# The last key tile of each half of an attention mix: one float32 product in place of three split products

## The chip, the cores and the metric

The kernel runs on the 8 NeuronCores of one Trainium2 chip. All cores run the same program on their own share of the rows and don't exchange anything. The metric is the device time in microseconds (us) of the slowest core. The profile is of one execution, on its slowest core.

## What is computed

Two rows of 1024 tokens with 256 features go through a half-step feed-forward block, an attention block and a second half-step feed-forward block, each behind a layer norm. The part that the change touches is the attention:

```python
q = (resid_pre @ Wq.T).reshape(b, s, H, DH)          # 16 heads of 128
k = (resid_pre @ Wk.T).reshape(b, s, H, DH)
v = (resid_pre @ Wv.T).reshape(b, s, H, DH)
scores = jnp.einsum('bqhd,bkhd->bhqk', q, k) / math.sqrt(DH)
scores = jnp.clip(scores, -1024.0, 1024.0) + _alibi_mask(H, s, s)[None]   # causal
attn = jax.nn.softmax(scores.astype(jnp.float32), axis=-1)
z = jnp.einsum('bhqk,bkhd->bqhd', attn, v)
out = jnp.einsum('bqhd,ohd->bqo', z, Wo.reshape(d, H, DH))
```

Everything is float32, with an accuracy to match.

## The kernel before

**Split products.** A float32 operand is kept as two parts in a shorter format (F32R): the rounded value, HI, and the remainder, LO. `mm3` (lines 66 to 70) multiplies two such operands with three TensorE products into the same bank: HI by HI, HI by LO, LO by HI. ScalarE (ACT) writes HI by a copy that rounds, VectorE (DVE) or GpSimd (POOL) writes LO as the difference. A few products of the first stage are made otherwise, on unsplit float32 operands with one call of `matmul` (`raw_item`, lines 1025 to 1049; the folding of the down weights, line 1120).

**The work of one core.** A core owns 256 of the 1024 tokens of a row as queries, 32 of each of the 8 blocks of 128 tokens. The heads are taken in four quads of four heads. A unit `u` is a quad and a block `g` of queries (32 queries by 4 heads, 128 rows); there are 32 units. For each unit PE makes the scores (`scores`), DVE clips them and adds the bias, ACT takes the exponential, POOL multiplies by one over the row sum (`norm`), PE transposes the probabilities by tiles of 128 keys (`turn`, line 978), ACT rounds the result into `p_t` (line 1269) and DVE writes the remainder (line 1431). For units with g of 4 and more the transposes come in two parts of up to four tiles, each part in one bank.

**The mix.** `mix(quad, half, c)` (lines 982 to 994) multiplies the layer-normed tokens, held in `value`, with the transposed probabilities of four units at once: half 0 has g = 0 to 3, half 1 has g = 4 to 7, and c is one of two chunks of 128 features. There are 4 x 2 x 2 = 16 mixes. Since the attention is causal, the last four key tiles of a half have 512, 384, 256 and 128 columns. The last key tile, of 128 columns, belongs to the last unit of the half alone (g = 3 or g = 7). The result goes through ACT (line 1277) and DVE (line 1439) into `mixed`, which is multiplied by the value weights later.

**The order.** `schedule()` lists all steps in one order, written out by hand, and each engine takes from that list the steps in which it has a part, in order. Each engine's queue is in order; semaphores join them. A unit's turn comes three units after its scores (`LAG`), and the mixes of a quad lie between the scores of the next. Bank 2 and bank 3 take the transposes in turn, banks 4 and 5 the mixes. `value` is filled in two steps of four tiles: ACT writes HI from `y2` (line 1307), POOL writes LO (line 904). `y2` is overwritten by the layer norm of the second half of the tokens (`ln2_apply` 2 and 3).

Of the kernel before, what the change touches and what calls it, by code (L numbers as in the profile page):

```python
# [29 lines left out]
P = 128  # L30
# [4 lines left out]
DC = D // P  # L35
# [57 lines left out]
def schedule():  # L93
# [123 lines left out]
    add("norm", 0)  # L217
    add("exp", 1)
    add("finish", 1, 0)
    add("ln2_stats", 2)  # L220
# [413 lines left out]
def build(nc, x, ug, dn, vecs, ws_dp, wq, wk, wv, wo, c_ident, c_had, c_bias, out):  # L634
    spill = nc.dram_tensor("w_dn_spill", [P, 2 * JC * D], F32).ap()
    whole = ExitStack()
    with whole:
# [8 lines left out]
        w_ug = sb("w_ug", [P, 2, JC, 2, DC, P], F32R)  # L646
        keys = sb("keys", [P, 2, DC, S], F32R)
        value = sb("value", [P, 2, KT, D], F32R)
        bias = sb("bias", [P, S])
# [40 lines left out]
        with ExitStack() as attention:  # L690
            fb = lambda n, shape, dt=F32: attention.enter_context(nc.sbuf_tensor(n, shape, dt))
            p_t = fb("p_t", [P, 2, (KT + 1) * 512], F32R)
            mixed = fb("mixed", [P, 2, DC, QT * 512], F32R)
            z_t = fb("z_t", [P, 2, 2, Q], F32R)
# [24 lines left out]
        t_done, t_hi, t_lo = sem("turned_done"), sem("turned_hi"), sem("turned_lo")  # L719
        mix_done, mix_hi, mix_lo = sem("mix_done"), sem("mix_hi"), sem("mix_lo")  # L720
        near_set, next_set = sem("near_bias_set"), sem("next_bias_set")
        proj_done, last_proj_done, r_done = sem("proj_done"), sem("last_proj_done"), sem("residual_done")
# [60 lines left out]
        def turned_place(u, n, w):  # L783

            g = u % KT
            if g < HG:
                first_col = 512 * (KT - 1 - g)  # L790
                return p_t[:, w, first_col:first_col + 640 * (g + 1)]\
                    .rearrange("p (i c) -> p i c", c=640)[:, :, 512:640]
            tiles = turn_parts(g)[n]
            return p_t[:, w, tiles[0] * 512:(tiles[-1] + 1) * 512]\
                .rearrange("p (i c) -> p i c", c=512)[:, :, g % HG * P:(g % HG + 1) * P]

        def turn_bank(k):
# [93 lines left out]
        def _(pool):  # L891
            nc.gpsimd.memset(minus_half[:, :], -0.5).then_inc(halves_set, 1)
            pool.wait_ge(halves_set, 1)
            for kind, *a in SCHEDULE:
# [7 lines left out]
                elif kind == "value":  # L902
                    pool.wait_ge(v_hi, a[0] + 1)
                    nc.gpsimd.tensor_tensor(group_of(value[:, LO, :, :], a[0]), y2[:, :, :],
                                            group_of(value[:, HI, :, :], a[0]).bitcast(F32), ALU.subtract)\
                        .then_inc(v_lo, 1)
                elif kind == "weight":
# [27 lines left out]
        def _(pe):  # L935
# [46 lines left out]
            def mix(quad, half, c):  # L982
                m = MIXES.index((quad, half, c))
                bank_is_free(("mix", quad, half, c))
                pe.wait_ge(v_lo, half + 1)
                pe.wait_ge(t_lo, through(TURNS, lambda e: e[0] == quad * KT + HG * half + HG - 1))
                tiles = HG * (half + 1)
                for t in range(tiles):
                    first = max(0, t - HG * half) * P
                    at = 512 * (KT - t) if half == 0 else 512 * t + first  # L990
                    last = mm3(nc, bank[4 + c][:, first:512],
                               [value[:, w, t, c * P:(c + 1) * P] for w in (HI, LO)],
                               [p_t[:, w, at:at + 512 - first] for w in (HI, LO)], t == 0, t == tiles - 1)
                last.then_inc(mix_done, 1)
# [196 lines left out]
        def _(act):  # L1191
# [67 lines left out]
            def turned_hi(u):  # L1259
                quad, g = divmod(u, KT)  # L1260
                if quad > 0 and g % HG == 0:
                    act.wait_ge(mix_done, MIXES.index((quad - 1, g // HG, DC - 1)) + 1)
                if u == HG:
                    act.wait_ge(own_in, 16 * KT)
                for n in range(len(turn_parts(g))):
                    k = TURNS.index((u, n))
                    cols = len(turn_parts(g)[n]) * P
                    act.wait_ge(t_done, k + 1)
                    nc.scalar.activation(turned_place(u, n, HI), turn_bank(k)[:, 0:cols]  # L1269
                                         .rearrange("p (t q) -> p t q", q=P), ACT.Copy).then_inc(t_hi, 1)  # L1270

# [8 lines left out]
            for kind, *a in SCHEDULE:  # L1280
# [24 lines left out]
                elif kind == "value":  # L1305
                    act.wait_ge(ln2.y_done, 2 * (a[0] + 1))
                    nc.scalar.activation(group_of(value[:, HI, :, :], a[0]), y2[:, :, :], ACT.Copy)\
                        .then_inc(v_hi, 1)
# [22 lines left out]
        def _(dve):  # L1331
# [93 lines left out]
            def turned_lo(u):  # L1425
                g = u % KT
                for n in range(len(turn_parts(g))):
                    k = TURNS.index((u, n))
                    cols = len(turn_parts(g)[n]) * P
                    dve.wait_ge(t_hi, k + 1)  # L1430
                    nc.vector.tensor_tensor(turned_place(u, n, LO), turn_bank(k)[:, 0:cols]  # L1431
                                            .rearrange("p (t q) -> p t q", q=P),
                                            turned_place(u, n, HI).bitcast(F32), ALU.subtract)\
                        .then_inc(t_lo, 1)
# [27 lines left out]
            for kind, *a in SCHEDULE:  # L1462
# [138 lines left out]
```

## Time and profile before

| | |
|---|---|
| Time, median of 2 runs | 298.85 us (297.08 and 300.62) |
| Profiled execution: its time | 298.84 us |
| Profiled execution: span of its slowest core (first to last instruction) | 297.0 us |
| Spans of the 8 cores | 293.7 to 297.0 us |
| PE, DVE, ACT, POOL busy | 95%, 63%, 48%, 26% of the span |

PE is TensorE's matmuls, PEld its weight loads, which run beside them. A matmul record lasts from its start to a modelled end and overlaps the next one, so the distance between the starts of two instructions tells what the first one costs in a dense row of them. A pair in brackets at the end of a timeline row is idle time ahead of the instruction and what ended it. The granted clock is the share of the full 2.4 GHz that TensorE got.

### The profile page before, as it was taken

The numbers are of one execution on the slowest core, as the hardware profiler recorded it, in microseconds if no ns is written. First come the engines' busy times: TensorE is split into PE (matmuls) and PEld (weight loads), VectorE is DVE, ScalarE is ACT, GpSimd is POOL, SyncE is SP. The second block draws the span as 40 slices with busy tenths as digits, with TensorE's granted clock in tenths as the row PEclk, the third lists the DMA queues.
The fourth block names the chain that finished last, engine by engine and source line by source line (L and its number), as shares of the span: only waits on it lengthen the run. The fifth ranks groups of instructions, "written<-read, shape, count | busy, mean of one in ns | idle before, by whom it ended". The sixth has DMA issues, their size and how long they took to land.

```text
span 297.0 us, 4782 instructions; the slowest of 8 cores (293.7 to 297.0 us)
## 1 busy us (share of the span) xinstructions
PE 283.0 (95%) x1767; PEld 250.0 (84%) x1767; DVE 187.9 (63%) x451; ACT 141.8 (48%) x291; POOL 78.3 (26%) x85
## 2 busy tenths in 40 slices
PE   8699999999999859999999999999989999999996
PEld 3688789788889649999889899899978999887996
DVE  2799986774436856888547678456784576326443
ACT  2565433346334374777435655325664266122341
POOL 1400000016001239364157621017473161001000
PEclk9799999999999999999999999999999999999999
DMA  6950002961100004121023200002282000000001
GB/s 159 309 207 0 1 1 88 267 195 38 35 2 0 19 0 113 43 96 36 2 71 107 74 35 2 0 0 68 70 325 71 0 3 0 0 2 0 2 0 35
DMA packets 8182, 18.40 MB, mean 62 GB/s; under 512 B 1120, under 2 KB 2016, under 8 KB 7776
## 3 DMA queue, kind: packets, MB, share of 16 engines
q1 hardware_dynamic: 7728, 17.96, 19.3%
q10 hardware_dynamic: 432, 0.14, 0.4%
q8 instruction: 14, 0.23, 0.3%
q14 instruction: 8, 0.07, 0.1%
HBM read 15.48 MB, written 2.36 MB: 60 GB/s over the span
## 4 chain that ended last, share of the span: by engine, by line
PE 85%; DVE 8%; ACT 2%; DMA 2%; issue 1%; POOL 0%; POOLq 0%; SPq 0%; DVEq 0%; ACTq 0%
PE bank L68 25%; PE bank L70 24%; PE bank L69 24%; PE bank L978 5%; PE bank L559 2%; DMA xs<-in_x 2%; PE bank L1120 1%; PE bank L496 1%; DVE p_t L1431 1%; PE bank L1040 1%; DVE y L483 1%; DVE ln_stats L461 1%; PE bank L1046 1%; DVE prob L1418 1%; ACT signed L505 0%
## 5 line engine op out<-in xcount | busy, mean ns | idle before, releaser
L916 POOL TENSOR_SCALAR prob<-prob,inv_sum 128x128 f32<-128x128 f32 (+7 forms) x32 | 24.0, 750 | 88.3 <-DVE inv_sum L1516 88.2
L910 POOL TENSOR_TENSOR w_split<-w_raw,w_split 128x512 fp32r<-128x512 f32 x28 | 35.9, 1293 | 24.8 <-ACT w_split L1233 24.8
L68 PE MATMUL bank<-ffn_y_t,w_ug 128*128 128x512 f32 (+1 forms) x100 | 35.8, 358 | 0.1
L68 PE MATMUL bank<-p_t,value 128*128 128x512 f32 (+1 forms) x96 | 33.4, 348 | 1.9 <-DVE p_t L1431 1.8
L70 PE MATMUL bank<-ffn_y_t,w_ug 128*128 128x512 f32 (+1 forms) x100 | 34.9, 349 | 0.0
L69 PE MATMUL bank<-ffn_y_t,w_ug 128*128 128x512 f32 (+1 forms) x100 | 34.9, 349 | 0.0
L1439 DVE TENSOR_TENSOR mixed<-bank,mixed 128x512 fp32r<-128x512 f32 x16 | 11.1, 692 | 36.4 <-ACT mixed L1277 36.4
L68 PE MATMUL bank<-keys,q_abs 128*128 128x512 f32 (+3 forms) x96 | 33.4, 348 | 0.0
L69 PE MATMUL bank<-p_t,value 128*128 128x512 f32 (+1 forms) x96 | 33.2, 346 | 0.0
L70 PE MATMUL bank<-p_t,value 128*128 128x512 f32 (+1 forms) x96 | 33.2, 346 | 0.0
L70 PE MATMUL bank<-keys,q_abs 128*128 128x512 f32 (+3 forms) x96 | 32.9, 343 | 0.0
L69 PE MATMUL bank<-keys,q_abs 128*128 128x512 f32 (+3 forms) x96 | 32.8, 342 | 0.0
L1269 ACT ACTIVATE p_t<-bank 128x512 fp32r<-128x512 f32 (+3 forms) x48 | 21.7, 490 | 20.1 <-PE bank L978 20.1
L1256 ACT ACTIVATE prob<-prob,minus_max 128x128 f32<-128x128 f32 (+7 forms) x32 | 24.7, 773 | 10.0 <-DVE minus_max L1418 9.7
L475 POOL TENSOR_TENSOR ln_rstd<-ln_var,minus_half 128x2 f32<-128x2 f32 (+1 forms) x10 | 7.1, 712 | 76.6 <-DVE ln_var L468 76.6
L1431 DVE TENSOR_TENSOR p_t<-bank,p_t 128x512 fp32r<-128x512 f32 (+3 forms) x48 | 25.0, 551 | 2.8 <-ACT p_t L1269 2.8
L1401 DVE TENSOR_SCALAR bank<-bank 128x512 f32<-128x512 f32 (+3 forms) x48 | 25.9, 555 | 1.4 <-PE bank L70 1.1
L604 DVE SCALAR_TENSOR_TENSOR ffn_hid<-bank,vec,ffn_silu 128x512 f32<-128x512 f32 (+1 forms) x24 | 15.9, 661 | 14.7 <-PE bank L70 13.2
L1277 ACT ACTIVATE mixed<-bank 128x512 fp32r<-128x512 f32 x16 | 9.6, 598 | 26.3 <-PE bank L70 26.2
L68 PEld LDWEIGHTS bank<-p_t,value 128*128 128x128 f32 x96 | 18.1, 188 | 4.7 <-issue 2.4
L68 PEld LDWEIGHTS bank<-ffn_y_t,w_ug 128*128 128x128 f32 x100 | 18.8, 188 | 3.3 <-DVE ffn_y_t L573 0.7
L978 PE MATMUL bank<-ident,prob 128*128 128x128 f32 x144 | 21.0, 274 | 0.6 <-DVE p_t L1431 0.5
(128 smaller groups left out, 715.9 us busy)
## 6 DMA issues: line engine op xcount, KB each, us to landing
raw_ug<-in_ug SPq DMA_DIRECT2D x8, 256.0 KB, 10.4
w_dn_spill<-q_abs SPq DMA_DIRECT2D x1, 2048.0 KB, 9.7
w_raw<-in_wv SPq DMA_DIRECT2D x8, 256.0 KB, 2.9
w_raw<-in_wo SPq DMA_DIRECT2D x8, 256.0 KB, 2.8
q_abs<-w_dn_spill SPq DMA_DIRECT2D x1, 2048.0 KB, 8.8
w_raw<-in_wq SPq DMA_DIRECT2D x6, 256.0 KB, 2.7
w_raw<-in_wk SPq DMA_DIRECT2D x6, 256.0 KB, 2.6
xs<-in_x SPq DMA_DIRECT2D x4, 256.0 KB, 8.6
```

The lines of the kernel that those rows point to most:

```text
L68: nc.tensor.matmul(out, lhs[HI], rhs[HI], start=start, stop=False, **kw)
L69: nc.tensor.matmul(out, lhs[HI], rhs[LO], start=False, stop=False, **kw)
L70: return nc.tensor.matmul(out, lhs[LO], rhs[HI], start=False, stop=stop, **kw)
L604: nc.vector.scalar_tensor_tensor(self.hid[:, n % 2, :], self.up_ps[n % 2][:, 0:self.tokens], self.vec[:, j:j + 1], self.silu[:, n % 2, :], ...
L910: nc.gpsimd.tensor_tensor(split(*a, LO), w_raw[:, n % RAW, :], split(*a, HI).bitcast(F32), ALU.subtract).then_inc(w_lo, 1)
L916: nc.gpsimd.tensor_scalar(row, row, inv_sum[:, u % KT:u % KT + 1], 1.0, ALU.mult, ALU.mult)\
L978: last = nc.tensor.transpose(turn_bank(k)[:, i * P:(i + 1) * P], prob[:, u % PROBS, t * P:(t + 1) * P], ident[:, :])
L1256: nc.scalar.activation(row, row, ACT.Exp, scale=-1.0, bias=minus_max[:, g:g + 1], accum_out=row_sum[:, g:g + 1]).then_inc(exp_done, 1)
L1269: nc.scalar.activation(turned_place(u, n, HI), turn_bank(k)[:, 0:cols] .rearrange("p (t q) -> p t q", q=P), ACT.Copy).then_inc(t_hi, 1)
L1401: nc.vector.tensor_scalar(ps, ps, CLIP, -CLIP, ALU.min, ALU.max).then_inc(clip_done, 1)
L1431: nc.vector.tensor_tensor(turned_place(u, n, LO), turn_bank(k)[:, 0:cols] .rearrange("p (t q) -> p t q", q=P), turned_place(u, n, HI).bitc ...
L1439: nc.vector.tensor_tensor(mixed[:, LO, c, cols], bank[4 + c], mixed[:, HI, c, cols].bitcast(F32), ALU.subtract).then_inc(mix_lo, 1)
```

## The change

The last key tile of every mix is multiplied with one float32 product of the unsplit operands in place of `mm3`. For this the 128x128 corner of the probabilities is written unrounded into the place of its HI part, by an ACT instruction of its own, and ACT and DVE split the other tiles of that part alone. The last value tile of half 1 (tile 7) is kept unrounded in place of its HI part; that of half 0 (tile 3) is still needed in split form by half 1, so POOL copies it unrounded, in two pieces, into two corners of `p_t`'s LO part that are no longer used (the step `corner_value`, ahead of `finish` 1, 0). `raw_value` and `raw_p` are float32 names for the memory of `value` and `p_t`.

```diff
+    add("corner_value")
     add("finish", 1, 0)
...
+        def split_part(g, n):
+            tiles = len(turn_parts(g)[n])
+            if not corner(g) or n < len(turn_parts(g)) - 1:
+                return slice(0, tiles)
+            return slice(1, tiles) if g < HG else slice(0, tiles - 1)
...
+        def corner_value(g, c):
+            if g == KT - 1:
+                return raw_value[:, HI, g, c * P:(c + 1) * P]
+            at = (512 * 5, 512 * 7 + 512 - P)[c]
+            return raw_p[:, LO, at:at + P]
...
@@ POOL
+                    tiles = TT if a[0] == 0 else TT - 1
+                    nc.gpsimd.tensor_tensor(group_of(value[:, LO, :, :], a[0])[:, 0:tiles, :], ...
+                elif kind == "corner_value":
+                    pool.wait_ge(ffn1.hid_done, G * JC)
+                    pool.wait_ge(ffn1.lo_done, G * JC)
+                    for c in range(DC):
+                        last = nc.gpsimd.tensor_scalar(corner_value(HG - 1, c), y2[:, TT - 1, c * P:(c + 1) * P], 1.0,
+                                                       1.0, ALU.mult, ALU.mult)
+                    last.then_inc(corner_set, 1)
@@ PE, mix
+                if quad == 0 and half == 0 and c == 0:
+                    pe.wait_ge(corner_set, 1)
...
+                    if t == tiles - 1:
+                        last = nc.tensor.matmul(bank[4 + c][:, first:512], corner_value(t, c),
+                                                raw_p[:, HI, corner_col(t):corner_col(t) + P],
+                                                start=False, stop=True)
+                        continue
@@ ACT, turned_hi
+                    tiles = split_part(g, n)
+                    turned = turn_bank(k)[:, 0:cols].rearrange("p (t q) -> p t q", q=P)
+                    if tiles != slice(0, len(turn_parts(g)[n])):
+                        at = 0 if g < HG else cols - P
+                        nc.scalar.activation(raw_p[:, HI, corner_col(g):corner_col(g) + P],
+                                             turn_bank(k)[:, at:at + P], ACT.Copy)
+                    nc.scalar.activation(turned_place(u, n, HI)[:, tiles, :], turned[:, tiles, :], ACT.Copy)\
+                        .then_inc(t_hi, 1)
@@ ACT, value
+                    tiles = TT if a[0] == 0 else TT - 1
+                    if a[0] == 1:
+                        nc.scalar.activation(raw_value[:, HI, KT - 1, :], y2[:, TT - 1, :], ACT.Copy)
@@ DVE, turned_lo
+                    nc.vector.tensor_tensor(turned_place(u, n, LO)[:, tiles, :], turned[:, tiles, :],
+                                            turned_place(u, n, HI)[:, tiles, :].bitcast(F32), ALU.subtract)\
@@ DVE, ln2_apply
                         dve.wait_ge(v_lo, a[0] // 2)
+                        dve.wait_ge(corner_set, 1)
```

## Rows read from the trace of the kernel before

**Rows 1.** The page, busy time of each engine, share of the span, instructions.
```profile
PE 283.0 (95%) x1767; PEld 250.0 (84%) x1767; DVE 187.9 (63%) x451; ACT 141.8 (48%) x291; POOL 78.3 (26%) x85
```
**Rows 2.** The page, chain that ended last, by engine.
```profile
PE 85%; DVE 8%; ACT 2%; DMA 2%; issue 1%; POOL 0%; POOLq 0%; SPq 0%; DVEq 0%; ACTq 0%
```
**Rows 3.** Stretches: us, busy (instructions) PE, PEld, DVE, ACT, POOL, clock, DMA.
```profile
112.00:150.00 38.00, 37.97 (x256) 35.26 (x256) 28.80 (x73) 23.63 (x49) 18.90 (x19) 1.00 0.20 56
150.00:210.00 60.00, 59.96 (x393) 54.97 (x392) 37.76 (x96) 30.48 (x62) 23.52 (x25) 1.00 0.16 49
```
**Rows 4.** Waits of PE, 105 to 262 us: total, times, longest.
```profile
PE bank L68 <- DVE p_t L1431: 1.8, 2, 1.5
PE bank L1040 <- DVE q_abs L1391: 1.6, 1, 1.6
PE bank L978 <- DVE p_t L1431: 0.5, 1, 0.5
```
**Rows 5.** Timeline of PE at one corner: start, duration, instruction.
```profile
225.55 0.22 PE L68 MATMUL bank<-p_t,value 128*128 128x128 f32 x1
225.60 0.27 PE L69 MATMUL bank<-p_t,value 128*128 128x128 f32 x1
225.72 0.28 PE L70 MATMUL bank<-p_t,value 128*128 128x128 f32 x1
225.83 0.40 PE L68 MATMUL bank<-keys,q_abs 128*128 128x384 f32 x1
226.06 0.33 PE L69 MATMUL bank<-keys,q_abs 128*128 128x384 f32 x1
226.23 0.34 PE L70 MATMUL bank<-keys,q_abs 128*128 128x384 f32 x1
```
**Rows 6.** Groups by line and form, PE: busy us, mean ns, idle before.
```profile
L1046 PE MATMUL bank<-near_bias,raw_qk 128*128 128x128 f32 x32 | 4.1, 277 | 0.4 <-ACT near_bias L1300 0.4
```
**Rows 7.** Timeline of PE at eight float32 records of 128 columns.
```profile
68.47 1.05 PE L1046 MATMUL bank<-near_bias,raw_qk 128*128 128x128 f32 x8
69.28 0.36 PE L68 MATMUL bank<-q_abs,ffn_hid_t 128*128 128x256 f32 x1
69.47 0.28 PE L69 MATMUL bank<-q_abs,ffn_hid_t 128*128 128x256 f32 x1
69.59 0.28 PE L70 MATMUL bank<-q_abs,ffn_hid_t 128*128 128x256 f32 x1
```
**Rows 8.** Timeline of PE at a float32 product of 512 columns, the fold.
```profile
34.79 1.02 PE L1120 MATMUL bank<-sum_dn,raw_had 128*128 128x512 f32 x2
35.24 0.79 PE L68 MATMUL bank<-ffn_y_t,w_ug 128*128 128x512 f32 x1
35.87 0.39 PE L69 MATMUL bank<-ffn_y_t,w_ug 128*128 128x512 f32 x1
36.11 0.39 PE L70 MATMUL bank<-ffn_y_t,w_ug 128*128 128x512 f32 x1
```
**Rows 9.** Groups by form, ACT, line 1269.
```profile
L1269 ACT ACTIVATE p_t<-bank 128x512 fp32r<-128x512 f32 x24 | 13.9, 598 | 10.7 <-PE bank L978 10.7
...
L1269 ACT ACTIVATE p_t<-bank 128x384 fp32r<-128x384 f32 x8 | 3.9, 489 | 4.6 <-PE bank L978 4.6
...
L1269 ACT ACTIVATE p_t<-bank 128x128 fp32r<-128x128 f32 x8 | 2.2, 272 | 1.5 <-PE bank L978 1.5
```
**Rows 10.** Groups by form, DVE, line 1431.
```profile
L1431 DVE TENSOR_TENSOR p_t<-bank,p_t 128x512 fp32r<-128x512 f32 x24 | 16.1, 685 | 1.6 <-ACT p_t L1269 1.6
...
L1431 DVE TENSOR_TENSOR p_t<-bank,p_t 128x384 fp32r<-128x384 f32 x8 | 4.4, 549 | 0.0
```
**Rows 11.** Timeline of POOL, 90 to 101 us.
```profile
94.27 0.38 POOL L916 TENSOR_SCALAR prob<-prob,inv_sum 128x128 f32<-128x128 f32 x1 [20.30 <-DVE inv_sum L1516]
96.11 0.70 POOL L475 TENSOR_TENSOR ln_rstd<-ln_var,minus_half 128x2 f32<-128x2 f32 x1 [1.47 <-DVE ln_var L468]
```
**Rows 12.** The page's groups, weight loads ahead of the mixes' products.
```profile
L68 PEld LDWEIGHTS bank<-p_t,value 128*128 128x128 f32 x96 | 18.1, 188 | 4.7 <-issue 2.4
```

More of the change, by code:

```diff
@@ L647, in build @@
         keys = sb("keys", [P, 2, DC, S], F32R)
+        with ExitStack() as raw:
+            raw_value = raw.enter_context(nc.sbuf_tensor("raw_value", [P, 2, KT, D], F32))
         value = sb("value", [P, 2, KT, D], F32R)
@@ L691, in build @@
             fb = lambda n, shape, dt=F32: attention.enter_context(nc.sbuf_tensor(n, shape, dt))
+            with ExitStack() as raw:
+                raw_p = raw.enter_context(nc.sbuf_tensor("raw_p", [P, 2, (KT + 1) * 512], F32))
             p_t = fb("p_t", [P, 2, (KT + 1) * 512], F32R)
@@ L720, in build @@
         mix_done, mix_hi, mix_lo = sem("mix_done"), sem("mix_hi"), sem("mix_lo")
+        corner_set = sem("corner_value_set")
         near_set, next_set = sem("near_bias_set"), sem("next_bias_set")
@@ L795, in turned_place, with corner, corner_col @@
                 .rearrange("p (i c) -> p i c", c=512)[:, :, g % HG * P:(g % HG + 1) * P]
+        def corner(g):
+            return g % HG == HG - 1
+        def split_part(g, n):
[3 more added lines that the diff above has]
+            return slice(1, tiles) if g < HG else slice(0, tiles - 1)
+        def corner_col(g):
+            return 512 * (KT - g) if g < HG else 512 * g + 512 - P
+        def corner_value(g, c):
[3 more added lines that the diff above has]
+            return raw_p[:, LO, at:at + P]
         def turn_bank(k):
@@ L903, in _ @@
                     pool.wait_ge(v_hi, a[0] + 1)
-                    nc.gpsimd.tensor_tensor(group_of(value[:, LO, :, :], a[0]), y2[:, :, :],
-                                            group_of(value[:, HI, :, :], a[0]).bitcast(F32), ALU.subtract)\
-                        .then_inc(v_lo, 1)
+                    tiles = TT if a[0] == 0 else TT - 1
+                    nc.gpsimd.tensor_tensor(group_of(value[:, LO, :, :], a[0])[:, 0:tiles, :], y2[:, 0:tiles, :],
+                                            group_of(value[:, HI, :, :], a[0])[:, 0:tiles, :].bitcast(F32),
+                                            ALU.subtract).then_inc(v_lo, 1)
+                elif kind == "corner_value":
[5 more added lines that the diff above has]
+                    last.then_inc(corner_set, 1)
                 elif kind == "weight":
@@ L990, in mix @@
                     at = 512 * (KT - t) if half == 0 else 512 * t + first
+                    if t == tiles - 1:
[3 more added lines that the diff above has]
+                        continue
                     last = mm3(nc, bank[4 + c][:, first:512],
                                [value[:, w, t, c * P:(c + 1) * P] for w in (HI, LO)],
-                               [p_t[:, w, at:at + 512 - first] for w in (HI, LO)], t == 0, t == tiles - 1)
+                               [p_t[:, w, at:at + 512 - first] for w in (HI, LO)], t == 0, False)
                 last.then_inc(mix_done, 1)
@@ L1306, in _ @@
                     act.wait_ge(ln2.y_done, 2 * (a[0] + 1))
-                    nc.scalar.activation(group_of(value[:, HI, :, :], a[0]), y2[:, :, :], ACT.Copy)\
+                    tiles = TT if a[0] == 0 else TT - 1
+                    if a[0] == 1:
+                        nc.scalar.activation(raw_value[:, HI, KT - 1, :], y2[:, TT - 1, :], ACT.Copy)
+                    nc.scalar.activation(group_of(value[:, HI, :, :], a[0])[:, 0:tiles, :], y2[:, 0:tiles, :], ACT.Copy)\
                         .then_inc(v_hi, 1)
@@ L1430, in turned_lo @@
                     dve.wait_ge(t_hi, k + 1)
-                    nc.vector.tensor_tensor(turned_place(u, n, LO), turn_bank(k)[:, 0:cols]
-                                            .rearrange("p (t q) -> p t q", q=P),
-                                            turned_place(u, n, HI).bitcast(F32), ALU.subtract)\
+                    tiles = split_part(g, n)
+                    turned = turn_bank(k)[:, 0:cols].rearrange("p (t q) -> p t q", q=P)
+                    nc.vector.tensor_tensor(turned_place(u, n, LO)[:, tiles, :], turned[:, tiles, :],
+                                            turned_place(u, n, HI)[:, tiles, :].bitcast(F32), ALU.subtract)\
                         .then_inc(t_lo, 1)
```

2 lines of the change are left out of this document (removed).

## The prediction

> **What bounds the kernel now.** I read the page's busy times first. PE is busy for 95% of the span and DVE, the next engine, for 63% [rows 1]. The page's chain of waits says the same of the path that ends last: PE holds 85% of it, DVE 8%, ACT 2% [rows 2]. Then the table by stretches: from 112 to 150 us and from 150 to 210 us, where most of the mixes lie, PE is busy for 37.97 of 38 us and 59.96 of 60 us at a granted clock of 1.00, while ACT and DVE are half to three quarters busy [rows 3]. Last, the waits of PE from 105 to 262 us, the stretch of the mixes: there are four idle stretches, 3.9 us in all, two of them (1.8 us) ahead of a mix, for the split probabilities that DVE writes [rows 4]. So the order of PE's own instructions sets the time there. A busy PE is not yet a paced PE, since matmul records overlap; what an instruction costs I take from the distance between starts (its pitch), never from its recorded duration.
>
> **What it removes from PE.** A mix is one (quad, half, c); there are 4 x 2 x 2 = 16. The last key tile of each multiplies 128 columns three times (hi*hi, hi*lo, lo*hi), 48 products in all. One such corner, standing for the 16, starts its three at 225.55, 225.60 and 225.72, and the next group starts at 225.83 [rows 5]. By those starts alone the three take 0.28 us. But the start after them is early: that 384-column product is followed at 226.06, 0.23 us on, where the same shape otherwise has a pitch of 0.17 (226.06 to 226.23). The missing 0.06 us belongs to the corner. So three narrow products take 226.06 - 0.17 - 225.55 = 0.34 us, 0.113 each.
>
> **What it adds to PE.** One float32 product on 128 columns. The kernel has such products already: L1046 multiplies unsplit operands 128 columns wide. It does so 16 times (2 pairs, 2 halves of the rows, 2 heads of a pair, 2 chunks of the depth) and has 32 records [rows 6], so a float32 product is two records, each with a weight load. Eight records (four products) start at 68.47, and the second product after them starts at 69.47; less one pitch of a 256-column product (69.47 to 69.59, 0.12) they end at 69.35 [rows 7]. That is 0.88 us for four products, 0.22 each, with the changes from split to float32 and back inside it. By starts alone (69.28 - 68.47) it would be 0.20. With one product between changes instead of four the edges may weigh more; I allow 0.24.
>
> Against this stands the wide float32 product of the fold: 34.79 to 35.87 less a 512-column pitch of 0.24 is 0.84 us, 3.5 times a split product of that width [rows 8]. At 512 columns float32 is dearer than three split products (0.72); at 128 it isn't, because the narrow split product has a pitch of 0.113, as long as a 256-column one, and not half of it. The Trainium skill (FP8 and Floating Point Precision, TensorE Precision Notes) says that true FP32 takes four passes through the array where reduced precision takes one; the wide fold agrees with that, and the 128-column rows show only a factor of two. By that count at the narrow pitch the sum would come out at +1.8 us instead of a gain (rival 3). The sum goes by the rows of the width that the change uses.
>
> PE per corner: 0.34 - 0.22 = 0.12 us; 16 corners: **-1.9 us**. Bounds: least 0.28 - 0.24 = 0.04, or -0.6 us; most 0.34 - 0.20 = 0.14, or -2.2 us.
>
> **The turns.** In the turns with g = 3 and g = 7 (8 of them) ACT writes the corner unrounded, 128 columns, and rounds 384 instead of 512. Its rows: 598 ns for 512, 489 for 384, 272 for 128 [rows 9]. Back to back two ACT instructions overlap by about 0.1 us (the pairs in a merged row are that much shorter than their sum), so ACT takes 0.272 + 0.489 - 0.1 = 0.66 us, +0.06. DVE subtracts 384 instead of 512 columns: 549 against 685 ns, -0.14 [rows 10]. Mixes wait for DVE, so the chain transposes, ACT, DVE, mix gets 0.06 - 0.14 = -0.08 us shorter. That shows only where PE waits for it, which is the two waits of a mix for p_t [rows 4]: **-0.2 us** at most in the two, where DVE alone is late in the second. Elsewhere ACT's 8 x 0.06 = 0.5 us lies beside PE, with ACT under two thirds busy [rows 3]; uncovered it would cost that 0.5 us. Behind the extra instruction on ACT's queue stand the exponential of the next unit and the next weight split; they come 0.06 us later, and PE shows no wait for either in rows 4.
>
> **Values, POOL and the new waits.** For the second half of the values ACT gets one more instruction (256 columns raw, 768 rounded; about +0.1 us, once) and POOL subtracts a quarter less. PE's queue isn't waiting for either. The new step on POOL, two copies of 128x128, stands between the first normalisation (94.27, 0.38 us) and the power for the layer norm at 96.11, which had 1.47 us of idle time ahead of it [rows 11]. Two copies at 0.38 us end at about 95.4, so 0.7 us of cover is left; without it the layer norm behind would start up to 0.76 us late. What they wait for, the last hidden split, must be done before the down products that feed this very layer norm, so the wait is over when POOL gets there. What waits for the copies comes later by POOL's own order: DVE's layer norm apply needs that power, and PE's first mix needs a unit that POOL normalises only afterwards. Each is costed at nothing. No DMA is moved or added.
>
> **Sum.** The profiled execution took 298.84 us (span 297.0). 298.84 - 1.9 - 0.2 = 296.7; I take **296.8**, as the second term is an upper bound. The median of the runs shown is 298.85, so the sum holds against it too, but those two runs lie 1.8 us to either side of it, as much as the whole gain. About 2% (6 us) is what a measurement of this kernel can tell from no change, and this gain is 0.7%.
>
> **Rivals.**
> 1. The gain is smaller: the narrow products cost only their starts (0.28 us) and a lone float32 product 0.24, or half of the shorter PE time comes back as waits, since PE then reaches the turns earlier while ACT and DVE take their old time. For it: the four waits that exist, and the DVE-bound stretch that ends in the second wait. Against: those waits are 3.9 us of 157. Price: -0.6 to -1.0 us, 298.0.
> 2. The change does nothing on the path: PE's shorter mixes are all eaten by waits for the turns. 298.8. Against it speak 98 us of PE with 0.07 us idle [rows 3].
> 3. A float32 product also takes four narrow passes: 4 x 0.113 = 0.45 against 0.34 us, 16 x 0.11 = +1.8 us, 300.6, slower. It decides as soon as the float32 product takes over 0.34 us. Against: 0.22 us in rows 7, two records each in rows 6. That is the count that the Trainium skill's page named above would give.
> 4. Slower beyond doubt: a lone float32 product between split ones drains the array, so that its two loads and two passes stand in line instead of overlapping. A load lasts 188 ns [rows 12] and a narrow float32 record 277 ns [rows 6], so 2 x 0.465 = 0.93 us against 0.34: +0.59 x 16 = +9.4 us, 308.2. Over 0.72 us per corner it would pass 2%. Against: in rows 7 the change of kind costs nothing that a start shows beyond the 0.07 us already counted.
>
> **How the numbers follow.** Forecast (0.08 to 0.14 us saved per corner, all on the path) 0.70; rival 1 0.15; rival 2 0.07; rival 3 0.04; rival 4 0.02; the last 0.02 for a gain over 2%, which no row supports. The forecast's own range is 296.4 (2.2 and 0.2 off) to 297.5 (1.3 off, 0.08 a corner); the spread of the runs before, 1.8 us to either side, is the larger uncertainty, and rivals 1 and 2 lie inside it. Range 294.8 to 299.3. Faster by over 2% (under 292.9) 0.02, within 2% 0.95, slower (over 304.8) 0.03: rival 4 and a little for what I don't see.
>
> **What would show it.** The corner in the timeline: two float32 records instead of three split ones, and 0.22 us from the corner's start to the corrected start of the next group (0.34 before). PE instructions down by 16 (16 x 3 out, 16 x 2 in). DVE's L1431 group with 16 of 512 and 16 of 384 columns instead of 24 and 8; ACT 8 records more there and one for the values. POOL's copies done by 96.1 us. The two waits of the mix for p_t not longer than 1.8 us. The forecast is wrong if the corner takes over 0.30 us, or if PE's idle time between 105 and 262 us grows by over 1 us.

## The result, and the profile after

The changed kernel takes **296.26 us** (median of 43 runs) against 297.53 us for the kernel before (42 runs). The ratio is 0.995, with a 95% interval of 0.9931 to 0.9969: a gain of 1.5 us, by the interval 0.9 to 2.05 us. The forecast was 296.8 of 298.84 us, a ratio of 0.993, just inside that interval at its end with the larger gain.

The page of the changed kernel: its span, busy times and chain by engine.

```profile
span 296.4 us, 4765 instructions; the slowest of 8 cores (292.8 to 296.4 us)
PE 282.8 (95%) x1751; PEld 249.3 (84%) x1751; DVE 186.8 (63%) x451; ACT 142.2 (48%) x300; POOL 78.3 (26%) x87
...
PE 83%; DVE 8%; DMA 3%; ACT 3%; issue 1%; POOL 1%; POOLq 0%; SPq 0%; DVEq 0%; ACTq 0%
```

Against [rows 1], PE has 16 records fewer (48 split products out, 32 float32 records in), ACT nine more (eight corners and one for the values) and POOL its two copies. In the chain [rows 2] PE gives up two points; DMA, ACT and POOL gain one each, and among the chain's lines stands one that before did not have, the load of a key weight (`DMA w_raw<-in_wk`, 1%). That line matters below.

The page shows core 4, which ran this execution at a mean granted clock of 0.988 where the others had 0.999 to 1.000. So its span says little, and I compare stretches. The measure that I use for every kernel is the **mix stage**: from the start of the first product of the first mix to the start of PE's last product, worked out for each core from its records. It leaves out the start of the program, which moves by 1 us and more from core to core and from run to run. A whole run's time is that of its slowest core, often one whose granted clock dipped, so where I give a **core span** it is the mean over the cores with a granted clock of 0.998 or more, leaving out the runs that the record counts as slow. For the kernel before it is 294.7 us (247 spans in one set of runs, 245 in another, 0.05 us apart), for the changed kernel 293.3 us (290 spans): 1.4 us less. The standard error of such a mean is 0.03 to 0.07 us.

The corner, from the timeline of PE in the changed kernel, at the place of [rows 5] (start, us, instruction):

```profile
225.57 0.38 PE L1029 MATMUL bank<-raw_p,raw_value 128*128 128x128 f32 x2
225.71 0.42 PE L68 MATMUL bank<-keys,q_abs 128*128 128x384 f32 x1
225.97 0.34 PE L69 MATMUL bank<-keys,q_abs 128*128 128x384 f32 x1
226.14 0.34 PE L70 MATMUL bank<-keys,q_abs 128*128 128x384 f32 x1
```

Read as the prediction read [rows 5], it takes 225.97 - 0.17 - 225.57 = **0.23 us** (forecast 0.22; before 0.34). The groups by form show one product in two records, 32 records in all:

```profile
L1029 PE MATMUL bank<-raw_p 128*128 128x128 f32 x16 | 3.1, 273 | 0.0
L1029 PE MATMUL bank<-raw_p,raw_value 128*128 128x128 f32 x16 | 3.1, 273 | 0.0
```

The turns, groups by form on ACT and DVE, to set against [rows 9, 10]:

```profile
L1317 ACT ACTIVATE p_t<-bank 128x512 fp32r<-128x512 f32 x16 | 9.5, 596 | 7.8 <-PE bank L1013 7.8
L1317 ACT ACTIVATE p_t<-bank 128x384 fp32r<-128x384 f32 x16 | 7.9, 493 | 4.4 <-PE bank L1013 4.4
...
L1315 ACT ACTIVATE raw_p<-bank 128x128 f32<-128x128 f32 x8 | 2.2, 277 | 3.0 <-PE bank L1013 3.0
```
```profile
L1484 DVE TENSOR_TENSOR p_t<-bank,p_t 128x512 fp32r<-128x512 f32 x16 | 11.0, 685 | 1.1 <-ACT p_t L1317 1.1
L1484 DVE TENSOR_TENSOR p_t<-bank,p_t 128x384 fp32r<-128x384 f32 x16 | 8.8, 550 | 0.7 <-ACT p_t L1317 0.7
```

Eight of the 512-column tiles have become 384-column ones on both engines, at the durations of before. POOL's copies, from its timeline, where [rows 11] stood:

```profile
94.07 0.38 POOL L951 TENSOR_SCALAR prob<-prob,inv_sum 128x128 f32<-128x128 f32 x1 [20.29 <-DVE inv_sum L1569]
94.41 0.57 POOL L939 TENSOR_SCALAR raw_p<-y 128x128 f32<-128x128 f32 x2
95.91 0.70 POOL L476 TENSOR_TENSOR ln_rstd<-ln_var,minus_half 128x2 f32<-128x2 f32 x1 [0.93 <-DVE ln_var L469]
```

They take 0.57 us, end at 94.98, and 0.93 us of the idle time ahead of the power is left.

Last, the waits of PE in the stretch of the mixes, 104 to 262 us, on core 2 (total, times, longest), beside [rows 4]:

```profile
PE bank L68 <- DVE p_t L1484: 1.6, 2, 1.4
PE bank L1082 <- DVE q_abs L1442: 1.6, 1, 1.6
PE bank L68 <- DVE q_t L1439: 0.6, 1, 0.6
PE bank L1013 <- DVE p_t L1484: 0.5, 1, 0.5
```

The wait for `p_t` is 0.2 us shorter. But a wait is there that before had not: 0.6 us of PE for `q_t`.

**Where that wait comes from.** On core 2, timeline of ACT, then DVE, then PE, shortly after the first mix (which starts at 108.09):

```profile
114.00 0.63 ACT L1275 ACTIVATE w_split<-w_raw 128x512 fp32r<-128x512 f32 x1 [2.73 <-DMA w_raw<-in_wk]
114.53 0.58 ACT L1291 ACTIVATE q_t<-bank 128x512 fp32r<-128x512 f32 x1
...
115.14 0.69 DVE L1439 SCALAR_TENSOR_TENSOR q_t<-bank,q_t 128x512 fp32r<-128x512 f32 x1 [1.69 <-ACT q_t L1291]
...
115.13 0.28 PE L70 MATMUL bank<-keys,q_abs 128*128 128x256 f32 x1
115.98 0.36 PE L68 MATMUL bank<-q_t,w_split 128*128 128x256 f32 x1 [0.57 <-DVE q_t L1439]
```

The same place of the kernel before, core 2, timeline of ACT (its first mix starts at 108.63):

```profile
112.65 0.63 ACT L1233 ACTIVATE w_split<-w_raw 128x512 fp32r<-128x512 f32 x1 [0.76 <-DMA w_raw<-in_wk]
114.03 0.60 ACT L1249 ACTIVATE q_t<-bank 128x512 fp32r<-128x512 f32 x1 [0.74 <-PE bank L70]
```

In ACT's queue the split of the key weight of pair 3 stands ahead of the rounding of `q_t`. Before, the weight was there in time: the split starts 4.0 us after the first mix, and ACT then waits 0.74 us for PE. After, the split waits 2.73 us for the load and starts 5.9 us after the first mix; the rounding, DVE's remainder and PE's next product follow it. PE's next start was due at 115.13 + 0.12 = 115.25 and comes at 115.98, and its first pitch is 0.20 instead of 0.12 us: 0.8 us in all. The distance from the first mix to the second says the same: 18.00 to 18.02 us on all cores before; after, 17.88 on core 1, where the load is in time, 18.68 on core 2, and 18.08 to 18.50 on the other six.

### The profile page after: what moved, and what is told of

It reads as the page before. It is cut to its first block, busy times and chain, and to the rows that moved or that the text cites. A ratio compares the mean times of both kernels' runs of the same rounds, so it can differ in the third digit from the quotient of the medians.

```text
span 296.4 us, 4765 instructions; the slowest of 8 cores (292.8 to 296.4 us)
## 1 busy us (share of the span) xinstructions
PE 282.8 (95%) x1751; PEld 249.3 (84%) x1751; DVE 186.8 (63%) x451; ACT 142.2 (48%) x300; POOL 78.3 (26%) x87
## 4 chain that ended last, share of the span: by engine, by line
PE 83%; DVE 8%; DMA 3%; ACT 3%; issue 1%; POOL 1%; POOLq 0%; SPq 0%; DVEq 0%; ACTq 0%
PE bank L68 24%; PE bank L70 23%; PE bank L69 23%; PE bank L1013 5%; PE bank L560 2%; DMA xs<-in_x 2%; DMA w_raw<-in_wk 1%; PE bank L1162 1%; PE bank L497 1%; PE bank L1029 1%; PE bank L1082 1%; DVE y L484 1%; DVE p_t L1484 1%; DVE ln_stats L462 1%; PE bank L1088 1%
## 5 line engine op out<-in xcount | busy, mean ns | idle before, releaser
L68 PE MATMUL bank<-p_t,value 128*128 128x512 f32 (+2 forms) x80 | 29.9, 374 | 1.6 <-DVE p_t L1484 1.6
L1317 ACT ACTIVATE p_t<-bank 128x384 fp32r<-128x384 f32 (+3 forms) x48 | 21.3, 473 | 16.8 <-PE bank L1013 16.8
L70 PE MATMUL bank<-p_t,value 128*128 128x512 f32 (+2 forms) x80 | 28.9, 361 | 0.0
L69 PE MATMUL bank<-p_t,value 128*128 128x512 f32 (+2 forms) x80 | 28.8, 360 | 0.0
L1484 DVE TENSOR_TENSOR p_t<-bank,p_t 128x384 fp32r<-128x384 f32 (+3 forms) x48 | 23.9, 528 | 3.7 <-ACT p_t L1317 3.7
L613 ACT ACTIVATE ffn_hid_t<-ffn_hid 128x512 fp32r<-128x512 f32 (+1 forms) x20 | 11.0, 548 | 21.8 <-DVE ffn_hid L605 21.8
```

The costliest lines, as they stand in the source:

```text
L68: nc.tensor.matmul(out, lhs[HI], rhs[HI], start=start, stop=False, **kw)
L69: nc.tensor.matmul(out, lhs[HI], rhs[LO], start=False, stop=False, **kw)
L70: return nc.tensor.matmul(out, lhs[LO], rhs[HI], start=False, stop=stop, **kw)
L1317: nc.scalar.activation(turned_place(u, n, HI)[:, tiles, :], turned[:, tiles, :], ACT.Copy)\
L1484: nc.vector.tensor_tensor(turned_place(u, n, LO)[:, tiles, :], turned[:, tiles, :], turned_place(u, n, HI)[:, tiles, :].bitcast(F32), ALU. ...
```

## The experiments

**My theory** after seeing the result: the corner gains what was forecast, and the late load of the key weight takes some of it back. **The rivals**: the float32 product gains less than its starts say; or the shorter PE time is eaten by the waits for the turns (rival 1 of the prediction), or the extra instructions on ACT cost it.

### The PE edit alone

The kernel before, with the corner as one float32 product of the rounded parts. The remainders are left out of the corner; ACT, DVE and POOL are as before.

```diff
+                    if t == tiles - 1:
+                        last = nc.tensor.matmul(bank[4 + c][:, first:512],
+                                                value[:, HI, t, c * P:(c + 1) * P].bitcast(F32),
+                                                p_t[:, HI, at:at + 512 - first].bitcast(F32),
+                                                start=False, stop=True)
+                        continue
```

> The kernel before, with the last key tile of every mix as one float32 product of the rounded (HI) parts read as float32; ACT, DVE and POOL do all that they did. It leaves the remainders out of that tile, so its output differs there. My theory (a float32 product of 128 columns takes 0.22 us, three split ones 0.34, PE's order sets the time): the corner takes 0.23 us by the starts in the timeline, and the time falls by 16 x 0.11 = 1.8 us, ratio 0.994. Rival (the gain comes from DVE's shorter subtraction and the shorter turns, not from PE): ratio 1.000. Rival (part of PE's gain comes back as waits for the turns): PE's waits for p_t grow over 1.8 us, ratio 0.997.

Measured: 295.93 us, ratio 0.9935 (0.9898 to 0.9971). The mix stage has a median of 182.10 us (all cores 182.08 to 182.21) against 183.65 before (183.59 to 183.69): **-1.55 us** for 16 corners, 0.097 each. The core span falls to 293.3 us, also 1.4 less than before. No key weight is late on any core (ACT's wait for it is 0.5 to 0.9 us). So the PE edit carries the gain by itself.

The mean of 0.097 us hides two kinds of corners. Take the distance from a corner's first start to the second start behind it, before less after (median of the eight cores): thirteen corners save 0.110 to 0.119 us, one saves 0.087, and two save nothing (0.003 and -0.009). Behind these two PE needs what DVE is still making. One is the mix that ends at 251 us; on core 2, before and then with the PE edit:

```profile
251.25 0.22 PE L68 MATMUL bank<-p_t,value 128*128 128x128 f32 x1
251.31 0.28 PE L69 MATMUL bank<-p_t,value 128*128 128x128 f32 x1
251.42 0.28 PE L70 MATMUL bank<-p_t,value 128*128 128x128 f32 x1
251.80 0.47 PE L68 MATMUL bank<-p_t,value 128*128 128x512 f32 x1
```
```profile
249.85 0.38 PE L992 MATMUL bank<-p_t,value 128*128 128x128 f32 x2
250.41 0.48 PE L68 MATMUL bank<-p_t,value 128*128 128x512 f32 x1 [0.17 <-DVE p_t L1437]
```

The corner got shorter, but the next mix starts 0.55 us behind the corner's start before and 0.56 us with the edit, when DVE's split of `p_t` is there. The other is the second mix of the stage: the transposes behind it start 0.15 us after DVE's split of an earlier part ends, 0.35 us behind the corner's start with either kind of product. PE's waits for `p_t` grow from 1.8 to 2.0 us. So the rival of waits for the turns holds at two corners of 16.

### The other edits alone

The changed kernel's ACT, DVE and POOL edits, but three split products at the corner again, on the parts of the neighbouring tile.

```diff
+                    if t == tiles - 1:
+                        near = 512 * (KT - t + 1) if half == 0 else 512 * (t - 1) + first - P
+                        last = mm3(nc, bank[4 + c][:, first:512],
+                                   [value[:, w, t - 1, c * P:(c + 1) * P] for w in (HI, LO)],
+                                   [p_t[:, w, near:near + P] for w in (HI, LO)], False, True)
+                        continue
```

> The changed kernel with all its edits on ACT, DVE and POOL, but with three split products of 128 columns again for the last key tile; they read the parts of the neighbouring tile, so the output differs. My theory: PE's corner takes 0.34 us as before; the waits of the first and of one later mix for p_t get 0.1 us shorter each, 0.2 us in all, and on most cores the wait for q_t behind a late load of a key weight appears (up to 0.7 us): ratio between 0.999 and 1.002. Rival (the edits beside PE carry the gain): 0.995.

Measured: 296.79 us, ratio 0.9959 (0.9925 to 0.9993). Mix stage 183.35 us (183.33 to 183.44), **-0.30**. Ahead of it, from the first transpose of probabilities to the first mix, 15.19 us against 15.28: -0.09, as the forecast's -0.08 for a turn's chain. The time fell by more than these 0.4 us, below the expected range and close to the rival's 0.995. The core span decides: 294.4 us against 294.7, 0.3 less, so the rival fails. No key weight was late, on any core. That is a second miss for the expectation: the edits beside PE alone don't make it late.

### The key weight's split moved behind

The changed kernel, with the split of the key weight of pair 3 taken behind the exponential and normalisation of unit 4, so that the rounding of `q_t` no longer stands behind the load.

```diff
-QUAD2_WEIGHTS = {5: [("q", 4)], 6: [("k", 4), ("q", 5)], 8: [("k", 5)]}
+QUAD2_WEIGHTS = {4: [("k", 3)], 5: [("q", 4)], 6: [("k", 4), ("q", 5)], 8: [("k", 5)]}
...
-    for kind in "qk":
-        add("weight", kind, 3)
+    add("weight", "q", 3)
```

> The changed kernel with ACT's and POOL's split of the key weight of pair 3 moved behind unit 4's exponential and normalisation, so that a late load of that weight no longer stands ahead of q_t's split on ACT's queue. My theory (0.4 us or more of PE's gain is given back at 112 to 117 us, where ACT waits for that load and the split of q_t, DVE and PE wait behind it): PE's wait for q_t goes to zero on all cores, from the first mix to the second 17.9 us on every core (now 17.9 to 18.7), and the time falls by 0.3 to 0.6 us against the changed kernel, ratio to before 0.993. Rival (the wait is an accident of the one profiled execution and costs the median nothing): 0.995 as for the changed kernel. Rival (the order costs elsewhere, as the later split delays the items that need it): 0.997 or more.

Measured: 296.56 us, ratio 0.9943 (0.9909 to 0.9977). ACT on core 2, timeline, first mix at 107.55:

```profile
112.82 0.60 ACT L1290 ACTIVATE q_t<-bank 128x512 fp32r<-128x512 f32 x1 [2.10 <-PE bank L70]
113.32 0.82 ACT L1297 ACTIVATE prob<-prob,minus_max 128x640 f32<-128x640 f32 x1
...
114.13 0.62 ACT L1274 ACTIVATE w_split<-w_raw 128x512 fp32r<-128x512 f32 x1
```

Its PE's waits from 104 to 262 us, core 2:

```profile
PE bank L68 <- DVE p_t L1483: 1.6, 2, 1.4
PE bank L1081 <- DVE q_abs L1441: 1.6, 1, 1.6
PE bank L1012 <- DVE p_t L1483: 0.5, 1, 0.5
```

The rounding now waits for PE, and PE's wait for `q_t` is gone, although the load is as late as in the changed kernel (table below). The mix stage is 181.98 us on the median core and 181.90 to 182.00 on all, where the changed kernel has 181.88 to 182.70. So what the late load takes is **0 to 0.7 us by core, 0.3 at the median**. The time of the slowest core can't show it, as the two intervals overlap nearly whole; the core span does: 292.9 us, where the changed kernel has 293.3 here and 293.2 in its second set of runs.

### The changed kernel again, and the kernel before again

Both without an edit, to see whether the late load belongs to one execution.

> The changed kernel itself once more. My theory (a 16 KB instruction fetch beside the load of the key weight delays one sixteenth of that load, which delays q_t's split behind it): on the cores where the load lands over 5 us after the first mix starts, PE waits 0.2 to 0.8 us for q_t, and from the first mix to PE's last product it takes 182.0 us plus that wait; most cores have it. Rival (an accident of the first profile): 182.0 us on all cores. Time as before, ratio 0.995.

Measured: 296.44 us, ratio 0.9946 (0.9906 to 0.9986). Mix stage 181.90 to 182.95 us, median 182.31. ACT waits 1.9 to 3.0 us for the key weight on all eight cores; on two of them, cores 1 and 7, that costs the stage nothing (181.96 and 181.90 us).

> The kernel before once more, one look. My theory (the late load of the key weight belongs to the changed kernel's timing): no core waits for q_t, the wait of ACT for the load of the key weight stays under 1.1 us on every core, and from the first mix to PE's last product it takes 183.6 to 183.7 us on all eight cores. Rival (both kernels have late loads in some executions): some cores wait, up to 0.8 us, and the changed kernel's gain isn't reduced by it.

Measured: 297.44 us in the profiled run. Mix stage 183.60 to 183.69 us, ACT's wait for the key weight 0.4 to 1.0 us on all eight cores. In two profiles of the kernel before the load is in time on 16 of 16 cores, in two of the changed kernel on 1 of 16. (In time means here that its last part lands by 4.4 us behind the start of the first mix, late that it lands at 4.6 us or after.)

### Eight small products ahead

The load is issued 1.18 us behind the start of the first mix in the changed kernel and 1.04 us before, 0.14 us apart. What differs by more is the place of a 16 KB instruction fetch, the queue `q8` of the page, which comes 14 times in each of these runs. This kernel is the changed one with eight small products at the start of PE's program, so that PE's instruction count, and with it the fetch, stands elsewhere when the load runs.

```diff
+                for _ in range(8):
+                    nc.tensor.matmul(bank[0][:, 0:16], zeros[:, 0:P], zeros[:, 0:16], start=True, stop=True)
```

> The changed kernel with 8 more small float32 products of zeros on PE at its start, where PE waits for the first layer norm; 32 more instructions on PE ahead of everything. My theory (the load of the key weight is late because a 16 KB fetch of PE's own instructions runs on the same DMA engines at that time, which it did on 7 of 8 cores of the changed kernel and did before the load on 7 of 8 cores of the kernel before): the fetches move by some 16 products in PE's order, the one near the first mix comes before the load again, the load lands within 3 us of its issue, PE's wait for q_t is gone on most cores, and the time falls by 0.3 us or more against the changed kernel: ratio to before 0.993 to 0.994. Rival (the load is late for another reason): the wait stays, ratio 0.995. If the fetch stays beside the load, the run tells nothing on this.

Measured: 296.77 us, ratio 0.9952 (0.9923 to 0.9981). Start of that fetch and landing of the last of the load's 16 parts, in us from the start of the first mix, worked out from the DMA records of cores 0 to 7:

```
kernel          fetch starts                               last part lands
before           0.9  3.2  0.9  0.8  1.5  0.8  1.3  0.8    3.8 3.8 4.0 3.6 3.9 3.7 3.8 3.6
before again     0.9  3.3  1.1  3.1  3.6  1.2  0.9  3.2    3.9 3.9 3.9 3.7 4.1 4.2 3.7 3.8
changed          2.9  1.0  3.2  2.3  2.7  2.2  2.2  2.3    5.4 3.8 5.9 5.3 5.5 5.7 5.4 5.5
changed again    3.3  2.1  2.7  2.2  3.6  2.1  3.1  2.2    5.8 5.1 5.4 5.5 6.1 5.4 5.8 5.0
split moved      3.1  2.2  3.0  2.3  3.0  2.4  3.5  2.5    5.7 5.5 5.9 5.3 5.5 5.2 6.0 5.4
eight products   1.1  1.0 -2.2 -1.7 -2.1 -2.0 -4.5  1.0    3.9 4.2 3.6 4.0 4.3 4.0 3.7 3.8
others alone     1.1  2.9  3.3  3.5  3.8  3.1  3.9  2.9    4.0 3.7 3.8 4.1 4.2 4.1 4.4 3.8
corner doubled   1.1  3.1  3.8  3.2  1.1  3.3  3.7  3.4    3.9 3.8 4.3 3.9 3.9 3.9 4.2 4.2
```

With the eight products the fetch starts at 1.1 us or earlier on every core, and no load is late: the mix stage is 181.95 us (181.87 to 181.99), the same as with the split moved. In the changed kernel the one core whose fetch comes early, core 1, is the one whose load is in time. When the load is late, one part is late and 15 are not; these are the 16 landings on core 2 of the changed kernel, same zero:

```
3.66 3.66 3.67 3.69 3.69 3.7 3.74 3.75 3.81 3.84 3.88 3.9 3.92 3.98 4.07 5.89
```

So a fetch beside the load is in every late case, but it isn't enough: the other edits alone, the doubled corner (below), the kernel before again on four cores and core 1 of before have the fetch in the same stretch and the load in time. Over all eleven profiles, 88 cores: where the fetch starts by 1.5 us, none of 35 loads is late; from 2.1 to 2.7 us, all 20 are; from 2.8 us on, 10 of 33. Those ten are all in the changed kernel's two profiles, the split moved and the last two key tiles; the other kernels have 23 such cores and no late load. What decides in that last group stays open. The records don't name the DMA engine of a packet, so that the fetch and the late part share one engine is my reading and not shown. The Trainium skill (DMA: Bandwidth & Descriptors, Queues, rings and completion order) says that each DMA engine takes turns between the queues that it has work for, a packet at a time; one late part of 16 agrees with a queue that waits on a single engine, and no run here shows the order within it. What sets the moment of the fetch stays open too: the other edits alone move it as far as the whole change does, the PE edit alone on three cores, and in the kernel before it moved on three more cores from one execution to the next, with no edit at all.

The time didn't fall below that of the changed kernel, which is a miss for the expectation: the feed-forward block's first product comes at 14.31 us instead of 13.02, 1.3 us later, more than the 0.3 us that the wait had cost (core span 0.9 us above the changed kernel's).

### The corner doubled

The changed kernel with each corner's float32 product issued twice, so its output counts that tile twice.

```diff
-                        last = nc.tensor.matmul(bank[4 + c][:, first:512], corner_value(t, c),
-                                                raw_p[:, HI, corner_col(t):corner_col(t) + P],
-                                                start=False, stop=True)
+                        for stop in (False, True):
+                            last = nc.tensor.matmul(bank[4 + c][:, first:512], corner_value(t, c),
+                                                    raw_p[:, HI, corner_col(t):corner_col(t) + P],
+                                                    start=False, stop=stop)
```

> The changed kernel with the float32 product of every corner issued twice, so the corner counts double and the output differs there. It measures the price of one float32 product between split ones. My theory (0.22 us, all on the path): the corner takes 0.45 us by the starts, and PE's time from the first mix's first product to PE's last product grows by 16 x 0.22 = 3.5 us, from 182.0 to 182.7 to about 185.6; ratio to before 1.007. Rival (four narrow passes, 0.45 us): +7.2 us, 1.019. Rival (PE has slack there): no growth, 0.995.

Measured: 299.56 us, ratio 1.0054 (1.0029 to 1.008). The timeline of PE on core 2:

```profile
225.71 0.61 PE L1030 MATMUL bank<-raw_p,raw_value 128*128 128x128 f32 x4
226.08 0.42 PE L68 MATMUL bank<-keys,q_abs 128*128 128x384 f32 x1
226.34 0.34 PE L69 MATMUL bank<-keys,q_abs 128*128 128x384 f32 x1
```

Two products take 226.34 - 0.17 - 225.71 = 0.46 us. The mix stage is 185.11 us (185.09 to 185.15, no load late); against 181.98, where none costs anything either, that is 3.13 / 16 = **0.20 us** a corner, below the expected 0.22. By corners, read as in the PE edit alone, fourteen cost 0.22 to 0.23 us more, and the two that lie ahead of a wait for DVE 0.06 and nothing. So a product added at the corner is paid in full at fourteen corners of 16: these are on the path.

### Two split products at the corner

The kernel before without its third product there (the remainder of the values times the rounded probabilities).

```diff
+                    if t == tiles - 1:
+                        nc.tensor.matmul(bank[4 + c][:, first:512], value[:, HI, t, c * P:(c + 1) * P],
+                                         p_t[:, HI, at:at + 512 - first], start=False, stop=False)
+                        last = nc.tensor.matmul(bank[4 + c][:, first:512], value[:, HI, t, c * P:(c + 1) * P],
+                                                p_t[:, LO, at:at + 512 - first], start=False, stop=True)
+                        continue
```

> The kernel before with two of the three split products at every corner; the third (LO by HI) is left out, so the output differs there. My theory (at 128 columns a float32 product costs as much as two split ones, so the change saves exactly one narrow product per corner): the corner takes 0.23 us, and from the first mix to PE's last product 182.1 us as with the float32 product and PE's edit alone; ratio 0.994. Rival (a change between split and float32 products costs something by itself): 0.1 us or more less than with the float32 product.

Measured: 295.42 us, ratio 0.9943 (0.9918 to 0.9969). Mix stage 181.97 us at the median. (One core has 182.40: there the key weight was late by the same pattern, its fetch at 2.7 us and its last part at 5.5, with none of the change's ACT, DVE or POOL edits in the kernel.) The split product left out was worth (183.65 - 181.97) / 16 = 0.105 us a corner: 0.111 to 0.117 at fourteen, nothing at the same two. With the PE edit alone thirteen of them saved 0.110 to 0.119, so one float32 product costs what two split ones do.

### The last two key tiles as float32

The changed kernel with the tile ahead of the corner, 256 columns wide, as one float32 product of the rounded parts too; that tile's remainders are left out.

```diff
+                    if t == tiles - 2:
+                        nc.tensor.matmul(bank[4 + c][:, first:512], value[:, HI, t, c * P:(c + 1) * P].bitcast(F32),
+                                         p_t[:, HI, at:at + 512 - first].bitcast(F32), start=False, stop=False)
+                        continue
```

> The changed kernel with the second last key tile of every mix, 256 columns wide, also as one float32 product, of the rounded parts read as float32; it leaves that tile's remainders out, so the output differs. My theory (float32 costs 0.84 us at 512 columns and 0.22 at 128, that is 0.43 at 256, against 3 x 0.12 = 0.36 for three split products): +0.07 us per mix, 16 x 0.07 = +1.1 us, from the first mix to PE's last product about 183.2; ratio to before 0.998 to 0.999. Rival (the gain goes on at 256 columns): -0.1 us per mix, 180.5, ratio 0.990.

Measured: 297.18 us, ratio 0.9979 (0.9952 to 1.0006). Timeline of PE on core 2:

```profile
229.30 0.59 PE L1034 MATMUL bank<-p_t,value 128*128 128x256 f32 x2
229.73 0.38 PE L1029 MATMUL bank<-raw_p,raw_value 128*128 128x128 f32 x2
229.87 0.47 PE L68 MATMUL bank<-keys,q_abs 128*128 128x512 f32 x1
230.18 0.39 PE L69 MATMUL bank<-keys,q_abs 128*128 128x512 f32 x1
```

The 256-column product takes 229.73 - 229.30 = 0.43 us, three split ones of that width 3 x 0.12 = 0.36: +0.07, or +1.1 over 16. The mix stage is 182.89 us on the core that is least disturbed, +0.9 against 181.98, and 183.29 at the median. In it are late loads for which PE waits on five cores, and on core 3, the longest with 184.27, a granted clock of 0.50 from 104 to 108 us and 0.66 from 108 to 112, with the load in time. So the gain ends at 256 columns. Here a float32 product costs 0.43 / 0.12 = 3.6 split ones, which agrees with the four passes that the Trainium skill (FP8 and Floating Point Precision, TensorE Precision Notes) counts; at 128 columns it is 0.22 to 0.23 / 0.113, a factor of two. The difference lies with the split product: from 256 to 128 columns the float32 price halves (0.43 to 0.22), while the pitch of a split product stays (0.12 to 0.113).

## Why the prediction was right, and where it was not

- **The corner, 0.34 to 0.22 us.** Confirmed by the rows (0.23) and by the doubled corner (0.22 to 0.23 for one product added where PE doesn't wait next). Rivals 3 and 4 fall with it: 0.45 us, four times the pitch of a narrow split product, and 0.93 us, a drained array.
- **The main term, 16 x 0.12 = -1.9 us.** Right in mechanism, too large: the PE edit alone gives -1.55 us. The price of a corner was right (0.11 to 0.12 at thirteen), the count of 16, "all on the path", was not: two corners lie just ahead of a wait for DVE and give nothing, and one gives 0.09. That is rival 1's second half, on a small scale. The 1.55 us lie within the forecast's own bounds (0.6 to 2.2).
- **The turns, -0.2 us at most.** About right: -0.30 in the stage for the other edits alone, and -0.09 ahead of the first mix. It doesn't add to the main term in full: both together, with no late load in the way, give 183.65 - 181.98 = 1.67 and 0.09 ahead, 1.76 us, where the parts sum to 1.94.
- **ACT's extra instructions, values, POOL, costed at nothing.** POOL's copies are hidden, as foretold. The extra ACT instructions show no cost in the stage.
- **The step that failed: "Behind the extra instruction on ACT's queue stand the exponential of the next unit and the next weight split; they come 0.06 us later, and PE shows no wait for either", with "No DMA is moved or added".** I named the weight split and looked at its place on ACT alone. It depends on a load, and what stands behind it on ACT, the rounding of `q_t`, was not 0.06 us late but up to 1.2 us in the first profile and 1.4 in the second (it starts 5.28 us behind the first mix where the load is in time, 6.45 and 6.69 on the worst cores). No transfer was moved by the code, yet one part of a load landed 1.3 to 2.1 us after the other fifteen. The new wait of PE takes back 0.3 us at the median core, 0.7 and 1.0 on the worst core of the two profiles. It has the shape of rival 1, a gain partly given back, but at a weight load and not at the turns, whose waits shrank from 1.8 to 1.6 us.
- **The forecast would be wrong, I wrote, if the corner took over 0.30 us or PE's idle time grew by over 1 us.** It took 0.23, and the idle time grew from 3.9 to 4.3 us on core 2.

Together: 1.76 us less 0.3 at the median core is 1.45 us, in the middle of the measured 0.9 to 2.05 and as much as the core span fell by (1.4). The forecast's 2.0 was too large by two of its corners and by this wait; what is left lies inside the range of 1.3 to 2.4 us that it allowed itself.

The best version that these runs point to is the changed kernel with the key weight's split moved behind (mix stage 181.90 to 182.00 us on every core). The time of its slowest core, ratio 0.9943, can't be told from the changed kernel's 0.995; its core span is 0.3 to 0.4 us shorter (292.9 against 293.2 and 293.3).

## What to carry to other kernels

Price a narrow product by its pitch at that very width: at 128 columns a split product costs as much as at 256 (0.11 to 0.12 us), so one float32 product costs two split ones and replaces three at a gain, while at 256 and 512 columns it costs 3.6 and 3.5 and loses. When an edit makes the bounding engine faster, look on each in-order queue for an instruction that depends on a load and stands ahead of what that engine needs next. Here, on core 2 before, 0.74 us lay idle between that instruction and the next one, one part of the load came 1.3 to 2.1 us late, and moving the instruction behind cost nothing. A saving of 0.1 us per place is to be read from the whole stage, over all places, and not from one place times their number: at a place with a wait just behind it the saving turns into wait.

## What the runs showed of the hardware that I had not expected

In the changed kernel a 256 KB load came 1.3 to 2.1 us late through one of its 16 parts on 15 of 16 cores, and in each late case of all profiles a 16 KB instruction fetch had started 2.1 to 3.6 us after the first mix, beside the load; 23 other cores had such a fetch from 2.8 us on and no late load. Where the fetch stands moved with edits that don't touch a DMA, and to a lesser degree between two executions of one kernel: with eight products of 16 columns at the start of the program it stood away from the load on all cores of the one execution profiled.
